# Normalising attention outputs by head rows through DRAM instead of by token tiles through transposes

### Which function is being tuned?

```python
split = lambda y: y.reshape(Bx, Tx, H, HD).transpose(0, 2, 1, 3)
q = split(x @ Wq.T + bq)
k = split(x @ Wk.T + bk)
v = split(x @ Wv.T + bv)
q_stp = q @ Wqs.T + bqs
k3 = k @ Wks.T + bks
v3 = v @ Wvs.T + bvs
cross_kv = jnp.cross(k3, v3, axis=-1)
scores = (jnp.einsum('bhqd,bhkd->bhqk', q, k) + jnp.einsum('bhqc,bhkc->bhqk', q_stp, cross_kv)) * temp
attn = jax.nn.softmax(scores, axis=-1)
out = jnp.einsum('bhqk,bhkd->bhqd', attn, v)
out = out.transpose(0, 2, 1, 3).reshape(Bx, Tx, Dx)
return out @ Wo.T + bo
...
h = jax.nn.relu(jnp.einsum('bsh,hi->bsi', hidden_states, W1) + b1)
return jnp.einsum('bsi,ih->bsh', h, W2) + b2
...
x = _layernorm(x + attention(x), axis=-1)
x = _layernorm(x + ffn(x), axis=-1)
```

### Which lines change?

`HALVED` is replaced by a rule, the projections' `PROJECT` is placed anew with a table of its own for the first batch, and the tail of a half is placed anew. The eight transposing and copying jobs of the two halves' values, `norm_staged`, and the two `oT` jobs go. Instead, after each unit SyncE's queue copies the value rows of the four heads from `attn` to `gathered`, row d * 16 + h, and the rows of sums to DRAM. After the fourth unit the sums come back as 128 x 64, VectorE takes reciprocals, they are stored to DRAM eight times over and loaded as 128 x 512 beside `gathered`, and GpSimd multiplies the two into `oT`. The rows of `woT` are permuted to match. Three jobs (`v`, `wo_staged`, `ffn2_staged`) issue their matmuls in four parts of 32 columns of the weights. The closing tail changes only the order of its columns.

```diff
-HALVED = {0: (4, 5, 7), 1: (4, 5, 7), 2: (5, 7), 3: (5, 7), 4: (5, 7), 5: (4, 5, 6, 7), 6: (4, 5, 7), 7: (3, 4, 5, 7)}
+PE_JOBS = ("q", "ac", "bd_staged", "k", "kbias", "v", "wo_staged", "x1T", "ffn1", "ffn2_staged", "norm_most")
...
-def tail_jobs(half, spaced):
-
-    jobs = {(0, 0): [("resid", half)], (0, 9): [("divide", half)], (1, 0): [("oT", half)], (1, 4): [("wo_staged", half)],
-            (1, 6): [("wo_stats", half)], (1, 7): [("stats1", half)], (2, 0): [("x1T", half)],
-            (3, 13 if spaced else 7): [("stats2", half)], (3, 15 if spaced else 13): [("store_out", half)]}
-    for pair, at in enumerate((4, 6)):
-        jobs[0, at] = [("norm_staged", (half, 2 * pair)), ("norm_staged", (half, 2 * pair + 1))]
-    for n, at in enumerate((2, 4, 6, 12 if spaced else 8)):
-        jobs[2, at] = [("ffn1", (half, n))]
-    for t, at in enumerate((0, 2, 4, 12 if spaced else 6)):
-        jobs[3, at] = [("ffn2_staged", (half, t))]
+def tail_jobs(half, late):
+
+
+    if late:
+        at = {"wo": (1, 4), "stats": (1, 6), "x1T": (2, 0), "ffn1": ((2, 4), (2, 8), (2, 10), (2, 12)),
+              "ffn2": ((3, 0), (3, 4), (3, 8), (3, 12))}
+    else:
+        at = {"wo": (0, 14), "stats": (1, 0), "x1T": (1, 10), "ffn1": ((1, 12), (1, 14), (2, 0), (2, 4)),
+              "ffn2": ((2, 6), (2, 8), (2, 10), (2, 12))}
+    u, s = at["stats"]
+    v, r = at["ffn2"][-1]
+    jobs = {(0, 0): [("resid", half)], (0, 1): [("gather", (half, GROUPS - 1))], (0, 3): [("sums_in", half)],
+            (0, 7): [("divide", half)], (0, 8): [("spread", half)], (0, 12): [("multiply", half)],
+            at["wo"]: [("wo_staged", half)], (u, s): [("wo_stats", half)], (u, s + 1): [("stats1", half)],
+            at["x1T"]: [("x1T", half)], (v, r + 1): [("stats2", half)], (v, r + 3): [("store_out", half)]}
+    for n in range(FC):
+        jobs[at["ffn1"][n]] = [("ffn1", (half, n))]
+        jobs[at["ffn2"][n]] = [("ffn2_staged", (half, n))]
...
-PROJECT = {(0, 0): [("x_load", 0)], (0, 12): [("q", 0)],
-           (1, 2): [("q", 1)], (1, 6): [("ac", 0)], (1, 9): [("split", 0)], (1, 12): [("ac", 1)],
-           (2, 12): [("bd_staged", 0)], (3, 8): [("bd_staged", 1)], (3, 12): [("k", 0)], (4, 0): [("k", 1)], (4, 2): [("k", 2)],
-           (4, 8): [("k", 3)], (4, 10): [("split", 1)], (4, 12): [("kbias", 0)], (4, 13): [("split", 2)],
-           (4, 15): [("store", 0), ("store_kb", 0)], (5, 2): [("v", 0)], (5, 6): [("v", 1)], (5, 12): [("store", 1)],
-           (6, 12): [("store", 2)], (7, 12): [("store", 3)]}
+PROJECT = {(0, 0): [("x_load", 0)], (0, 8): [("q", 0)], (0, 10): [("q", 1)], (0, 14): [("ac", 0)],
+           (1, 0): [("ac", 1)], (1, 8): [("bd_staged", 0)], (1, 9): [("split", 0)], (1, 12): [("bd_staged", 1)],
+           (3, 10): [("k", 0)], (4, 0): [("k", 1)], (4, 4): [("k", 2)], (4, 8): [("k", 3)], (4, 10): [("split", 1)],
+           (4, 12): [("kbias", 0)], (4, 13): [("split", 2)], (4, 15): [("store", 0), ("store_kb", 0)],
+           (5, 0): [("v", 0)], (5, 8): [("v", 1)], (5, 12): [("store", 1)], (6, 12): [("store", 2)], (7, 12): [("store", 3)]}
+PROJECT_ALONE = {(0, 0): [("x_load", 0)], (1, 0): [("q", 0)], (1, 4): [("q", 1)], (1, 8): [("ac", 0)], (1, 9): [("split", 0)],
+                 (1, 12): [("ac", 1)], (2, 0): [("bd_staged", 0)], (2, 4): [("bd_staged", 1)], (2, 8): [("k", 0)], (2, 12): [("k", 1)],
+                 (3, 0): [("k", 2)], (3, 4): [("k", 3)], (3, 8): [("kbias", 0)], (3, 9): [("split", 1)], (3, 13): [("split", 2)],
+                 (4, 0): [("v", 0)], (4, 4): [("v", 1)], (4, 15): [("store", 0), ("store_kb", 0)], (5, 12): [("store", 1)],
+                 (6, 12): [("store", 2)], (7, 12): [("store", 3)]}
...
-                jobs += [("load", -1), ("load_kb", -1), ("stage_v", -1)]
+                jobs.append(("stage_v", -1))
+            if tail_before and (u, s) == (0, 4):
+                jobs += [("load", -1), ("load_kb", -1)]
+            if s == 1 and u % GROUPS and (u < GROUPS or project_next):
+                jobs.append(("gather", divmod(u - 1, GROUPS)))
             if tail_before:
-                jobs += tail_jobs(1, False).get((u, s), [])
+                jobs += tail_jobs(1, True).get((u, s), [])
...
-            halved = product and c in HALVED[u]
+            if not part:
+                free = not any(kind in PE_JOBS for kind, _ in jobs) and c >= (2 if tail_before or u else TILES // 2)
+            halved = product and free
...
+        gathered = sb("gathered", [P, HALF], F32)
+        head_sums = sb("head_sums", [P, H * HALF // P], F32)
+        sums_spread = sb("sums_spread", [P, HALF], F32)
...
+        sums_kept = nc.dram_tensor("sums_kept", (H, HALF), F32, kind="Internal").ap()
+        recips_kept = nc.dram_tensor("recips_kept", (HD, H * HALF), F32, kind="Internal").ap()
...
-                            mm = nc.tensor.matmul(bank[:, t, :], xT[:, at:at + P], W("wvT"), start=True, stop=True)
+                            mm = by_columns(bank[:, t, :], P, xT[:, at:at + P], W("wvT"))
...
-                    elif kind == "norm_staged":
-                        half, t = i
-                        wait(pe, S["attn_saved"], seg.after("saved", GROUPS - 1 if half == 0 else -1))
-                        bank = by_tile(score_slot((kind, i)))
-                        for g in range(GROUPS):
-                            mm = nc.tensor.transpose(bank[:, g, :], attn[:, half, g, t * P:(t + 1) * P], W("ident"))
-                        mm.then_inc(S["score_filled"], 1)
...
-                    elif kind == "oT":
-                        wait(pe, S["o_divided"], seg.after("o_tok", ("divide", i)))
-                        bank = score_slot((kind, i))
-                        for t in range(HT):
-                            mm = nc.tensor.transpose(bank[:, t * P:(t + 1) * P], o_tok[:, t, :], W("ident"))
-                        mm.then_inc(S["score_filled"], 1)
...
-                        wait(pe, S["score_read"], seg.after("score", ("oT", i)))
+                        wait(pe, S["o_divided"], seg.after("o_tok", ("multiply", i)))
                         bank = by_tile(score_slot((kind, i)))
                         for t in range(HT):
-                            mm = nc.tensor.matmul(bank[:, t, :], oT[:, t * P:(t + 1) * P], W("woT"),
-                                                  start=True, stop=True)
+                            mm = by_columns(bank[:, t, :], P, oT[:, t * P:(t + 1) * P], W("woT"))
...
-                            mm = nc.tensor.matmul(bank[:, 0:D], hid[:, c, t * P:(t + 1) * P], W("w2", c * P, P),
-                                                  start=(c == 0), stop=(c == FC - 1))
+                            mm = by_columns(bank[:, 0:D], P, hid[:, c, t * P:(t + 1) * P], W("w2", c * P, P),
+                                            start=(c == 0), stop=(c == FC - 1))
...
-                        heads = bank.rearrange("p (h r) -> p h r", r=VW)
-                        nc.scalar.activation(o_raw[:, i[1]], heads[:, :, 0:HD + 1],
-                                             ACT.Identity).then_inc(S["score_read"], 1)
...
-                        nc.scalar.activation(oT[:], bank[:], ACT.Identity).then_inc(S["score_read"], 1)
...
-                        dve.wait_ge(S["score_read"], seg.after("score", ("norm_staged", (i, HT - 1))))
-                        nc.vector.reciprocal(recip[:], o_raw[:, :, :, HD]).then_inc(S["sums_inverted"], 1)
+                        dve.wait_ge(S["sums_in"], seg.after("sums_in", ("sums_in", i)))
+                        nc.vector.reciprocal(head_sums[:], head_sums[:]).then_inc(S["sums_inverted"], 1)
...
-                        nc.gpsimd.tensor_tensor(o_tok[:].rearrange("p t (h d) -> p t h d", d=HD), o_raw[:, :, :, 0:HD],
-                                                recip[:].unsqueeze(3).broadcast_to([P, HT, H, HD]),
-                                                ALU.mult).then_inc(S["o_divided"], 1)
+                    elif kind == "multiply":
+                        pool.wait_ge(S["recip_in"], seg.after("recip_in", ("spread", i)))
+                        alone(pool)
+                        pool.wait_ge(S["gathered"], seg.after("gathered", ("gather", (i, GROUPS - 1))))
+                        alone(pool)
+                        nc.gpsimd.tensor_tensor(oT[:], gathered[:], sums_spread[:], ALU.mult).then_inc(S["o_divided"], 1)
...
+                    elif kind == "gather":
+                        half, g = i
+                        wait(sp, S["attn_saved"], seg.after("saved", -1 if i == (1, GROUPS - 1) else half * GROUPS + g))
+                        alone(sp)
+                        if g == 0:
+                            wait(sp, S["o_divided"], seg.after("o_tok", ("multiply", 1 - half)))
+                            alone(sp)
+                        sp.dma_start(sums_kept[GH * g:GH * (g + 1)], attn[HD:P:VW, half, g, :]).then_inc(S["sums_out"], 16)
+                        for hh in range(GH):
```

(54 more changed lines are left out.)

### Where does the old version spend its time?

The page is one execution under the profiler, slowest core; times in us unless marked ns, Lnnn a source line. Parts: engine busy times, 40 slices in busy tenths (PEclk is TensorE's granted clock), DMA queues, the critical chain, the costliest instruction groups (busy, mean ns, idle before and its releaser), DMA issues.

```text
span 789.3 us, 17626 instructions
## 1 busy us (share of the span) xinstructions
PE 753.4 (95%) x6286; PEld 224.7 (28%) x6289; DVE 650.3 (82%) x702; ACT 645.2 (82%) x1265; POOL 218.9 (28%) x344
## 2 busy tenths in 40 slices
PE   8499999999999999999999999999999999999996
PEld 3012222232222223332232223233232223222334
DVE  6688999789898888889888988889898988989214
ACT  4016999899988998889988998899988898888972
POOL 3300211063131432354123341354014220313032
PEclk9569999999999999999999999999999999999999
DMA  3626000034334000124344000124334000100000
GB/s 127 137 43 152 3 3 3 18 76 94 68 65 99 4 1 5 30 51 91 77 82 101 3 3 3 31 45 90 73 65 103 2 4 4 30 4 3 4 27 15
DMA packets 29512, 36.20 MB, mean 46 GB/s; under 512 B 8081, under 2 KB 18193, under 8 KB 29425
## 3 DMA queue, kind: packets, MB, share of 16 engines
q1 hardware_dynamic: 29424, 35.08, 20.5%
HBM read 18.94 MB, written 16.12 MB: 44 GB/s over the span
## 4 chain that ended last, share of the span: by engine, by line
PE 80%; DVE 11%; issue 3%; ACT 3%; DMA 2%; SPq 0%; DVEq 0%; POOLq 0%; POOL 0%; ACTq 0%
PE pv_bank L513 29%; PE score_bank L476 28%; DVE neg_max L971 9%; PE score_bank L522 7%; PE score_bank L683 4%; PE row_bank L495 3%; ACT probs L815 2%; PE score_bank L606 2%; PE pv_bank L616 1%; PE score_bank L664 1%; DMA stacked_max<-max_row 1%; PE score_bank L573 1%; DVE stats L852 1%; PE pv_bank L712 0%; PE score_bank L646 0%
## 5 line engine op out<-in xcount | busy, mean ns | idle before, releaser
L971 DVE TENSOR_REDUCE neg_max<-row_bank 128x1 f32<-128x1024 f32 x512 | 606.6, 1218 | 89.6 <-PE row_bank L495 85.4
L815 ACT ACTIVATE probs<-score_bank 128x512 f32<-128x512 f32 x1024 | 551.4, 597 | 71.2 <-issue 50.5
L495 PE MATMUL row_bank<-k_op,q_op 51*128 51x512 bf16 x1024 | 318.6, 391 | 16.9 <-DMA k_op<-stacked_kb 8.2
L476 PE MATMUL score_bank<-q_op,k_op 54*128 54x512 bf16 x1024 | 311.3, 382 | 6.9 <-ACT probs L815 4.7
L513 PE MATMUL pv_bank<-probs,v_cur 128*32 128x256 f32 (+1 forms) x2776 | 291.2, 491 | 0.9
L476 PEld LDWEIGHTS score_bank<-q_op,k_op 54*128 54x128 bf16 x1024 | 66.9, 93 | 291.7 <-ACT probs L815 254.8
L513 PEld LDWEIGHTS pv_bank<-probs,v_cur 128*32 128x32 f32 x2776 | 54.7, 108 | 130.1 <-issue 79.4
L1044 POOL CAST max_parts<-neg_max 128x16 bf16<-128x16 f32 x32 | 6.3, 198 | 257.7 <-DVE neg_max L971 257.7
L495 PEld LDWEIGHTS row_bank<-k_op,q_op 51*128 51x128 bf16 x1024 | 64.7, 94 | 44.2 <-DVE neg_max L971 33.2
L1085 POOL TENSOR_TENSOR pre_ln<-y_raw,x_b 128x128 f32<-128x128 f32 x28 | 12.9, 461 | 116.2 <-ACT y_raw L795 116.2
L764 ACT ACTIVATE max_row<-pv_bank 128x128 bf16<-128x128 f32 x32 | 9.1, 283 | 31.2 <-PE pv_bank L578 31.2
(11 more groups left out here) (134 smaller groups left out, 428.4 us busy)
## 6 DMA issues: line engine op xcount, KB each, us to landing
k_op<-stacked_k SPq DMA_DIRECT2D x32, 192.0 KB
q_op<-stacked_q SPq DMA_DIRECT2D x30, 192.0 KB
stacked_q<-q_parts SPq DMA_DIRECT2D x15, 192.0 KB, 2.3
stacked_k<-k_parts SPq DMA_DIRECT2D x15, 192.0 KB, 3.0
xT<-x_t SPq DMA_DIRECT2D x4, 512.0 KB, 6.3
resid_in<-x SPq DMA_DIRECT2D x8, 256.0 KB, 3.0
stacked_q<-q_parts SPq DMA_DIRECT2D x15, 128.0 KB, 2.7
stacked_k<-k_parts SPq DMA_DIRECT2D x15, 128.0 KB, 3.1
```

What stands on the lines that cost most here:

```text
L476: nc.tensor.matmul(bank[:], k_op[rows, 2 * g + pair, c * P:(c + 1) * P], q_op[rows, 2 * g + pair, qh * HALF:(qh + 1) * HALF], start=True, ...
L495: mm = nc.tensor.matmul(half_of(bank, kh), q_op[r:r + KB, 2 * g + pair, q0:q0 + P], half_of(k_op[r:r + KB, 2 * g + pair], kh), start=True, ...
L815: nc.scalar.activation(probs[:, c % PROBS_RING, hh, :], bank[:], ACT.Exp).then_inc(S["score_read"], 1)
L971: nc.vector.tensor_reduce(neg_max[:, unit % 2, hh, t:t + 1], bank[:], AX_X, ALU.max, negate=True).then_inc(S["row_read"], 1)
```

### How fast was the old version?

| | before |
|---|---|
| time, median of 3 runs | 789.56 us (789.11 to 790.7) |
| profiled execution, its own time | 791.15 us |
| its span in the trace | 789.3 us |
| granted TensorE clock, mean | 0.979 |
| PE (TensorE) busy | 753.4 us, 95% |
| DVE (VectorE) busy | 650.3 us, 82% |
| ACT (ScalarE) busy | 645.2 us, 82% |
| POOL (GpSimd) busy | 218.9 us, 28% |
| chain that ended last | PE 80%, DVE 11%, issue 3%, ACT 3%, DMA 2% |
| 256 KB load of `resid_in`, issue to landing | 3.0 us |
| 192 KB store of `stacked_q`, issue to landing | 2.3 us |

### What did the forecast say?

TensorE was taken to bound the kernel where the change acts, VectorE's maxima once jobs are gone. Terms 11 + 1.5 + 2 + 1, given as 15 us, led to 775 us, range 765 to 787 us.

### Faster or slower?

The kernel now needs 1.3% less time.

| | before | after |
|---|---|---|
| time, median of 4 runs each | 790.13 us | 780.25 us (779.45 to 781.15) |
| ratio of after to before | | 0.9874, 95% interval 0.986 to 0.9888 |
| span of the profiled execution | 789.3 us | 778.3 us |

The kernel is 9.9 us faster. First the page of the kernel after: busy times, then the chain that ended last by engine and by line, then two groups of instructions.

What follows compares the result with a forecast made beforehand.

Steps and rivals of the forecast that it cites:

- The main cause: Pairs of steps with removed transposes: TensorE loses 35 jobs, two-job pairs fall from 3.25 us to VectorE's 2.44 us.
- the 28 `norm_staged` jobs: Fourteen pairs of steps with two transposing jobs each: only 0.8 of 1.2 us come back per pair, 11 us gained.
- The `oT` jobs: Seven pairs of steps with one such job: 2.65 us falls to VectorE's 2.44 us, 0.2 us each, 1.5 us gained.
- The column form: 41 jobs with matmuls 128 wide in column parts: 0.1 us gained or lost a job, counted as 1 us gained.
- the trip is off the path: Reciprocals' store and load through DRAM: land some 6 us behind step 8, the projection 12 steps further on; no cost.
- strongest case for the other side: Column form loses 16 us, SyncE's queue waiting for the reciprocals' store holds units a few us: 793 us; slower 0.08.
- the even spacing gains: Even spacing of the other jobs, with 35 copies saved on ScalarE: credited with 2 us gained.

### Why was the prediction right in direction and size, and where its terms were not?

The forecast was 775 us with a range of 765 to 787 us; the kernel went from 790.13 to 780.25 us, a gain of 9.9 us for the 15 us forecast (its terms, 11 + 1.5 + 2 + 1, add up to 15.5 us). The mechanism was right. Three of the four terms were too small, the fourth had the wrong sign, and a cost that was put at nothing was not nothing; that these errors partly cancel is luck. A unit below is half of a sequence's queries times four heads, 32 in the kernel.

**The main cause.** The forecast said that TensorE loses 35 transposing jobs, that a pair of steps with two of them falls to VectorE's pace, and that this carries the gain. That is what happened. With those jobs alone taken out of the kernel before, and nothing else changed, it took 775.71 us, ratio 0.9814: a gain of 14.6 us, half as much again as the whole change. The rest of the change together gives back 4.5 us.

**Terms of the sum.** The forecast gave 11 us to the 28 `norm_staged` jobs, 0.8 us for each pair of steps with two of them. With only the transposes gone these pairs went from 3.30 to 2.44 us, which is 0.86 us each and 11.9 us in all. The `oT` jobs were put at 1.5 us, as their pair was to fall to VectorE's 2.44 us and no lower. VectorE did not rule there: from the half product before the job to the next product 2.50 us became 2.05 us, and the seven gave 3.1 us. The column form was taken at 1 us gained; undoing it cost 2.1 us, and the units without a held queue bear that out.

**A step that failed: the trip is off the path.** The forecast put the reciprocals' transfers at 2.3 and 3.0 us and saw that the projection stands far enough behind. It did. But the queue that carries them is also the one that carries the next unit's maxima, and it waits in order. The forecast's strongest case for the other side named exactly this hold, as a few us. In the first unit of the last batch the store of the reciprocals took 5.09 us among the loads of queries and keys, the maxima went out late, TensorE's scores waited 1.9 us, and the granted clock read 0.76, 0.50 and 0.89 in the three stretches of 2 us behind. With that one wait moved behind the maxima, and all transfers kept, the kernel took 777.82 us, 2.4 us less, and that unit 19.1 instead of 22.0 us. With no trip at all it took 777.64 us, the same. So the held queue is shown as a cost; that the traffic costs nothing is not shown, as without the trip another load, that of the next batch's input, took 6.9 and 7.3 us instead of 4.3 and 5.5 us and held two units. The Trainium skill's page "DMA: Bandwidth & Descriptors", section "Anatomy of one DMA — SWDGE (gpsimd) path", says, in its account of transfers that GpSimd issues, that DMA engines do not wait on semaphores and that any such wait happens on the issuing sequencer; by that rule everything behind the wait in that sequencer is held, and the trace agrees for SyncE's queue too: the maxima left 0.40 us after the load that had waited.

**The other step that failed: the even spacing gains.** The forecast credited the new places, with ScalarE's copies saved, with 2 us. They cost: with the jobs of projections and tails back in their old steps, on the kernel with the wait moved, it took 774.97 against 777.82 us. That term, +2 us forecast and -2.8 us measured, is the largest error of the sum. The first units show it: the second to fourth, which have no tail, are 3.7 us longer with the projections moved into them, and only 1.8 us of it come back in the two units behind. The first units of the second and third batch won 0.3 us and nothing from their lost transposes, because three more projection jobs stand in them. Why the even places cost on the whole is open. One candidate is that they leave only 100 of the 143 pairs without a job to the halving rule, and the old places 117; at the 0.09 us a pair that eight units with no other difference show, 17 pairs would be 1.5 us of the 2.8 us, argued and not shown.

With the transposes (14.6 us) and the column form (2.1 us) on one side and the held queue (2.4 us) and the places (2.8 us) on the other, 11.5 us are accounted for and 9.9 us were measured; the other 1.6 us are open. The trip's traffic, the late stores of maxima and the halving rule may all be in them.

**What the forecast did not see.** It passed over the rule that halves products. On the new places it is worth much: with the old table in its place, on the kernel with the wait moved, it took 787.98 us, 10.2 us more and hardly better than before (ratio 0.9986). On the new places the old table halves 34 products in pairs that have a job, and such a pair took 3.37 us instead of 3.06 us; the pairs without a job that it leaves whole cost little. So table and places belong together, and a change that moves one must move the other. What the rule brings on the old places was not measured by itself.

### What carries over to other kernels?

Price a removed job by the pace that is left when it is gone: two in one pair of steps gave back 0.86 of 1.2 us, one alone, which was to give back 0.2 us by that rule, gave 0.45 of 0.6 us, so the pace that is left has to be read in the pair itself. Before a length is charged to a job, look where its ends fall: the `oT` jobs stand before the copy that ends the measured unit. A detour through DRAM costs by its place in a queue, so put every wait for a store behind whatever in that queue is due sooner. A run without the detour is not a clean bound: taking transfers out lets others meet that did not meet before. When several parts change together, take the main one alone: here it was faster than the sum, which shows that something in the rest cost time.

### What did the runs show of the hardware?

In the changed kernel a 256 KB store from 128 rows took 2.6 us on a quiet queue and 4.6 to 5.1 us beside four loads of 192 KB; with the jobs in their old places an 8 KB store of sums took 5.07 us beside a load of 512 KB. That load of 512 KB took 4.2 to 5.6 us in the kernels whose queue held four loads of 192 KB back behind it, and 6.0 to 7.8 us in those where they followed at once (the kernel before, the same without transposes, and the changed one without its trip). A landing time read in a quiet stretch is not a bound in a busy one.

Nor is a quiet stretch sure: a 32 KB store that took 1.4 to 1.5 us in most units took 3.4 us once with the DMA engines 8% busy or less, and each of the eight traces has at least one such store of 2.9 us or more.

A wait of TensorE of 1.9 us was followed by a granted clock of 0.50, and a product of 1.91 instead of 0.99 us. The Trainium skill's page "TensorE: Matmul & The Clock Gate", Part 1, gives the same two levels, 1.2 and 2.4 GHz, and the trace agrees: 0.50 in the window from 608 to 610 us and 1.00 two windows later.

A matmul with weights of 128 columns in full float precision is not cheaper whole than in four parts of 32 columns: 1.08 against 1.15 us busy for an `ffn2_staged` job (30.3 / 28 and 32.2 / 28), with 32 instead of 8 matmul records.
